# The order of VectorE's input rounding and activation centring in the feed-forward loop

**Profile.** The page is one execution under the profiler, slowest core; times in us unless marked ns, Lnnn a source line. Parts: engine busy times, 40 slices in busy tenths (PEclk is TensorE's granted clock), DMA queues, the critical chain, the costliest instruction groups (busy, mean ns, idle before and its releaser), DMA issues. The chain is left out here.

```text
span 1175.3 us, 24889 instructions
## 1 busy us (share of the span) xinstructions
PE 1053.3 (90%) x9168; PEld 781.5 (66%) x9247; DVE 889.5 (76%) x1610; ACT 696.2 (59%) x1135; POOL 605.2 (51%) x637
## 2 busy tenths in 40 slices
PE   5899997689997999878999989798898799999995
PEld 5777776534343667456777766596665788888883
DVE  5589998889999887667888888588747555655638
ACT  4565772777777645467888876395354344544530
POOL 4444446345656223357888887303785255555510
PEclk9999998899999999879999989658989899999998
DMA  8573531878777223222222220384796477678878
GB/s 309 176 256 116 163 106 43 163 189 206 191 198 197 78 69 114 77 70 55 56 56 56 56 55 2 113 332 173 198 235 233 153 243 243 233 245 280 315 270 301
DMA packets 133819, 194.63 MB, mean 166 GB/s; under 512 B 68102, under 2 KB 70316, under 8 KB 132904
## 3 DMA queue, kind: packets, MB, share of 16 engines
q1 hardware_dynamic: 117368, 149.45, 41.8%
q0 software_dynamic: 8544, 24.68, 6.6%
q10 hardware_dynamic: 7792, 18.96, 5.3%
HBM read 127.47 MB, written 44.48 MB: 146 GB/s over the span
## 5 line engine op out<-in xcount | busy, mean ns | idle before, releaser
L470 PE MATMUL ps_y<-kv,toep 128*128 128x288 f32 x640 | 156.5, 407 | 4.6 <-DMA toep<-taps_padded 2.3
L470 PEld LDWEIGHTS ps_y<-kv,toep 128*128 128x128 f32 x640 | 121.1, 190 | 39.4 <-DMA toep<-taps_padded 3.9
L1672 POOL TENSOR_TENSOR vw<-at_pf,kw 128x1024 bf16<-128x1024 f32 x64 | 136.6, 2134 | 2.7 <-ACT kw L1732 2.7
L164 POOL TENSOR_TENSOR kv<-kx 128x1024 f32<-128x1024 f32 x32 | 60.6, 1895 | 85.6 <-DVE outT L524 35.4
L2658 POOL DMA_INDIRECT expert_results<-e_yo,target x47 | 70.0, 1489 | 56.0 <-ACT e_yo L2705 56.0
L1728 ACT ACTIVATE at_pf<-ps_st 128x1024 f32<-128x1024 f32 x64 | 65.5, 1024 | 40.5 <-PE ps_st L1868 37.9
L1779 DVE TENSOR_REDUCE at_negmax<-ps_s 128x4 f32<-128x1024 f32 x64 | 78.4, 1225 | 2.4 <-PE ps_s L1829 0.5
L1148 PEld LDWEIGHTS ps_eg<-e_xT,e_w 128*128 128x128 bf16 x1128 | 69.0, 100 | 14.6 <-DVE e_w L2759 2.2
L1148 PE MATMUL ps_eg<-e_xT,e_w 128*128 128x128 bf16 x1128 | 73.1, 223 | 3.6 <-DVE e_xT L2766 3.6
L1101 PE MATMUL ps_fH<-w1T,f_qaT 128*128 128x512 bf16 x256 | 64.4, 396 | 11.1 <-ACT f_h L1006 8.9
L2759 DVE COPY e_w<-expert_weights 128x4096 bf16 x47 | 57.7, 1227 | 18.5 <-issue 18.5
(11 more groups left out here) (443 smaller groups left out, 3082.5 us busy)
## 6 DMA issues: line engine op xcount, KB each, us to landing
e_parts<-down_parts SPq DMA_DIRECT2D x47, 512.0 KB
w_raw<-in_L_ffn_w ACTq DMA_DIRECT2D x32, 512.0 KB, 4.2
toep<-taps_padded SPq DMA_DIRECT2D x32, 256.0 KB, 3.7
f_draw<-in_L_ffn_rw SPq DMA_DIRECT2D x16, 512.0 KB, 4.5
down_parts<-f_dparts SPq DMA_DIRECT2D x16, 512.0 KB, 2.9
expert_weights<-expert_results SPq DMA_DIRECT2D x16, 512.0 KB, 10.6
x_res<-in_x SPq DMA_DIRECT2D x4, 1024.0 KB
c_in<-in_ctx SPq DMA_DIRECT2D x4, 1024.0 KB
```

The costliest lines, as they stand in the source:

```text
L164: pool.tensor_tensor(pairs[:, :, :, 0:HD0], x[:, :, 0:HD0].unsqueeze(2).broadcast_to([P, ROWS_N, WIDE, HD0]), sliding_rows(x, 0, 1, WIDE), ...
L470: last = pe.matmul(y[:, l * B:(l + 1) * B, :, WIDE - 1:], toep[h % 2][:, (DC - 1 - l + m) * P:(DC - l + m) * P], kv[h % 2][:, m * B:(m + 1 ...
L1672: pool.tensor_tensor(pl[u % 4][:, :, :, :], pf[u % 2][:, :, :, :], ph[u % 4][:, :, :, :], ALU.subtract)\
```

**Starting point.**

- median of 3 runs: 1173.6 us (1171.22 to 1178.27)
- the profiled execution: its own time, its span: 1177.06 us, 1175.3 us
- busy in the stretch 252 to 300 us (48 us): VectorE, TensorE, ScalarE, GpSimd: 46.15, 44.83, 38.01, 29.59 us
- granted TensorE clock in that stretch: 1.00
- `centre` passes (L919) start in two steps of the loop: 290.87 and 299.52 us
- shortest, median and longest of the first rounding pass (L605), ns: 517, 883, 1581
- shortest, median and longest of the second rounding pass (L606), ns: 427, 1380, 1387
- idle of `square` (ScalarE) until `centre` in the stage: 22.0 us in 13 waits

**Reference program.**

```python
def _activation_quant(x):
    scale = 127.0 / jnp.clip(jnp.max(jnp.abs(x), axis=-1, keepdims=True), EPS_ACT)
    return jnp.clip(jnp.round(x * scale), -128, 127) / scale
def _bitlinear(x, w, b):
    xn = _layer_norm(x)
    xq = _activation_quant(xn)
    wq = _weight_quant(w)
    return jnp.einsum('bsd,fd->bsf', xq, wq) + b
h = _bitlinear(x, w1, b1)          # 512 -> 2048
h = jax.nn.gelu(h, approximate=False)
return _bitlinear(h, w2, b2)       # 2048 -> 512
```

**Change tried.** In steps -2 and -1 nothing moves. From step 0 to step 12, `quantise_x(n + 3)` stands right behind `centre(n + 1)` in VectorE's program. The other engines' programs are the same.

```diff
             def step(n, p):
-                if runs(n + 3) and not (known(n) and n == -3):
+                if known(n) and -3 < n < 0:
                     quantise_x(n + 3, 1 - p)
                 if known(n) and n == -2:
                     other_variances()
...
                 if runs(n + 1):
                     centre(n + 1, 1 - p)
+                if runs(n + 3) and not (known(n) and n < 0):
+                    quantise_x(n + 3, 1 - p)
                 if known(n) and n == NT:
                     low_of_batch()
                     low_of_keys(0)
```

**Predicted.** The prediction took VectorE to bound the feed-forward loop, with a step of 8.65 us. A loop gain of 0 to 2 us and a step 0 loss of about 0.5 summed to -2 to +0.5 us; it forecast 1172.8 us, between 1167.5 and 1177.5.

**After the run.** Change in run time: -0.34%.

| | before | after |
|---|---|---|
| median, us (9 runs each) | 1173.49 (1169.3 to 1178.27) | 1168.7 (1166.78 to 1171.48) |
| ratio after/before, 95% interval | | 0.9966 (0.9949 to 0.9982) |
| the profiled execution: its time, its span, us | 1177.06, 1175.3 | 1167.62, 1165.9 |
| VectorE, GpSimd busy in the whole span, us | 889.5, 605.2 | 889.3, 614.5 |
| feed-forward, from the first reduction of the activation (VectorE) to the first product of the keys (TensorE), us | 142.6 (241.7 to 384.3) | 140.5 (240.4 to 380.9) |

The ratio is worth 4.0 us (2.1 to 6.0). The two profiled executions differ by 9.4 us, far more: that of before was 3.6 us above its median. By stages, the trace of after is 1.3 us ahead where the feed-forward begins, 3.4 us where it ends, and 6 us more are gained behind it, where the instructions are the same.

The account below looks back on a forecast made before the run.

Parts of the forecast that it names:

- sum of -2 to +0.5 us: Whole kernel: loop gain of 0 to 2 us over 13 steps, with about 0.5 us of delay at step 0.
- VectorE bounds the loop, and ScalarE's earlier start gains nothing: Loop: VectorE busy 46.15 of 48 us; ScalarE no longer idling up to 1.8 us stays off the path.
- The holds add up to the same: Loop: centring held 0.2 to 0.4 us, rounding passes held as before; holds again 1.2 to 1.4 us a step.
- sum of 1.35 us a step: Two rounding passes before: 0.92 and 1.38 us against 0.52 and 0.43 at their shortest; the difference is waiting for GpSimd.
- The loop gains 0 to 0.15 us a step: Loop, with holds summing to 1.2 to 1.4 us again: 0 to 2 us gained over 13 steps.
- Step 0 loses 0.5 us, as the rounding no longer fills a wait for the Gelu: Step 0: rounding filled VectorE's wait, which lasted 1.48 us more; moved behind it, it delays what follows about 0.5 us.
- The centring might wait for the Gelu each step: Loop, strongest slow side: margin 0.25 to 0.4 us; if missed by 0.4 us in 13 steps, 1179 us.

**Why the prediction was right in direction and too small in size.**

**What the runs show.** The kernel became 4.0 us faster (ratio 0.9966, 0.9949 to 0.9982), in a second set 3.3 us (0.9972, 0.995 to 0.9994). The trace shows 1.8 to 2.1 us of it in the feed-forward, 142.6 us before against 140.5 and 140.8 after. The main cause is there: a step of the loop went from 8.65 to 8.46 us. VectorE's first held pass of a step cannot finish before GpSimd's weight split ends, and from that end to the rounding of the activation, which starts GpSimd's next round, VectorE needs 3.54 us instead of 3.72. That holds in steps with and without the loop's turn (a turn does two steps, so every second step has it). What left this stretch is the short instruction ahead of the centring (0.24 us). The forecast of 0.8 us (1172.8 us, with a range on both sides of the time before) hardly named a direction, and its sum of -2 to +0.5 us reached no further than half of the 4.0 us measured. That the time lies within the range is owed to the range being wider than the sum.

**VectorE bounds the loop, and ScalarE's earlier start gains nothing: right, but only half of the bound.** The prediction took VectorE as what sets the step, and ScalarE's idle time as worth nothing. VectorE was busy 46.15 of 48 us, yet 1.3 us of one step in two, and 1.0 us of the other, was a hold: GpSimd's round is the other half of the cycle. With the bias addition left out and the weight split's subtraction made a second cast, in the old order, the stage took 12.0 us less and the two rounding passes 0.55 and 0.43 us instead of 0.92 and 1.38. The page on SBUF of the Trainium skill ("SBUF — State Buffer", section "Who interferes with whom") says that a VectorE pass in a two-port mode and a GpSimd instruction exclude each other for a whole instruction, and that a tensor_reduce takes no part in it. The traces agree: each held pass ended 0.3 us behind a GpSimd instruction, or 1.1 us behind it for the longer centring pass, and the tensor_reduce, which has GpSimd's cast beside it in each step, took 2.27 to 2.29 us throughout. The records of the two engines overlap by some 0.2 us where one frees the other, so a recorded end stands for the release only to that much. ScalarE's earlier start did gain once: near the start of the stage GpSimd waited for the sum of squares in one step (0.20 us before, nothing after).

```profile
260.41 0.55 POOL L1051 TENSOR_TENSOR f_sc<-f_sc,pow_half 128x1 f32<-128x1 f32 x1 [0.20 <-ACT f_sc L1015]
```

That is a row of the kernel before. From one rounding of the activation to the next it took 8.90 us there, and 8.46 in the kernel after.

**The holds add up to the same: right.** The prediction had the passes wait as long as before, only others of them. Before, the first rounding pass was held 0.38 us in one step of two (0.04 in the other) and the second 0.95; after, the centring is held 0.33 in one step of two (0.01 in the other) and the first rounding pass 0.95. The prediction put 0.2 to 0.4 on the centring. Its sum of 1.35 us a step took the row of one step for all of them.

**The loop gains 0 to 0.15 us a step: the step that failed.** It measured 0.17 to 0.20 in eleven of the 12 steps and 0.44 in the one named above, 2.5 us in all; less the 0.4 us of step 0 that is the stage's 2.1. The prediction summed durations and holds, and left out where the short instruction of the centring (0.24 us, the mean) stands. Before, it lay behind the release by the split, in the stretch that sets the step; now it lies in front of it, and the rest of the stretch grew by only 0.06 us (3.72 - 0.24 = 3.48, now 3.54).

What made room for it ahead of the release differs. In one step of two it took up time in which the pass behind it is held anyway. In the step with the loop's turn VectorE's first pass was held for no more than 0.04 us, and the room came from the empty time ahead of the first of VectorE's instructions, which shrank from 0.40 to 0.24 us (from 0.06 to nothing in the other steps). With 0.40 us of it the centring would have been ready only some 0.06 us ahead of the split's end (an estimate, 0.22 less 0.16), where a pass that was ready 0.11 us ahead lost its turn to the addition in another kernel.

The runs bound these two terms, but isolate neither. With only the mean moved ahead of the rounding passes, steps took 8.67 to 8.69 us: the addition then went first at the split's end, and both rounding passes followed it. That kernel also put 0.28 us of waiting between the mean and the held pass, so it is no clean test of the mean. Without the bias addition and with a cast for the subtraction, both orders had a stage of 130.6 us, but there TensorE was busy without a gap and set the steps of 7.78 us. Ahead of that the new order's steps were shorter by 0.06 to 0.16 us (7.16 and 7.25 us against 7.31, 7.50 against 7.66) though no pass was held. So the shorter empty time is worth something by itself where VectorE alone sets the step. That the order mean, centring, addition, rounding shortens the held stretch is read from the traces.

**Step 0 loses 0.5 us, as the rounding no longer fills a wait for the Gelu: right, 0.4.** VectorE waited 2.40 us for the Gelu instead of 1.48, and reached the rounding of the activation 2.37 us after the start of the centring's short instruction instead of 1.98.

**The centring might wait for the Gelu each step: it did not.** The margin is 0.2 us, under the 0.25 to 0.4 that were estimated; with the bias addition left out and a cast for the subtraction, in the new order, the wait came, 0.52 us in each step from 296 us on.

**The other 2 us stay open.** Stages behind the feed-forward took 784.1 us before and 784.8 and 785.0 us after, so no trace shows a gain there. The new order with one more pass of 2.3 us, its stage at 142.2 us, was still at 0.9981 (0.9964 to 0.9998) of before; the kernel with the mean alone ahead, its stage 1.4 us longer than before, at 0.9984 (0.9969 to 1.0). An unchanged copy of before came to 1.0003 (0.9988 to 1.0018). The first two lie under what their stages allow, but each interval reaches some 2 us to either side. The later stages, of equal instructions, ranged from 781.2 to 786.0 us beside the 791.0 of the longest execution. That scatter of single executions is as large as what is unexplained; no run here tells it from a small effect of timing on the later stages.

**What to carry to other kernels.**

Where a pass is held by another engine, its own duration doesn't price a move: measure from the event that frees it to the next event that starts the other engine's round, and see which instructions lie in that stretch. Short instructions moved ahead of the release are free only if the held pass is still waiting when the release comes. And first price the hold itself: here its removal brought 12 us of the stage, six times what the reordering gained, before TensorE became the bound. A test that removes a hold says something of the order only while no other engine sets the step: check that in its trace.

**What was unexpected of the hardware.**

Which of two waiting instructions ran at the split's end differed by small offsets. The centring queued 0.53 us ahead of that end (295.00 against 295.53) ran before the addition; a rounding pass queued 0.11 us ahead of it (296.46 against 296.57, the addition's record starting at 296.51) did not, and took 1.62 us. In all loop steps of the kernels before and after, the pass that ran first was ready 0.2 to 0.7 us ahead of the split's recorded end; with the mean alone ahead, passes ready from 0.11 us ahead of it to 0.19 us behind it came second. "SBUF — State Buffer" of the Trainium skill, in the section "Who interferes with whom", says that the order of issue decides who blocks; here the pass's record starts 0.05 us ahead of the addition's and the addition still went first, a difference so near to the records' overlap that it neither confirms nor refutes the rule.

The transposing DMA of the rounded input landed 2.4 us after its issue in the kernel after (median of 15), against 3.8 before. It is issued 2.1 us behind the end of the issue of a 512 KB load now (273.13 against 271.00 us), and was issued 0.9 us behind it before (299.39 against 298.51). That may be the reason; no run tests it. In the stretch 252 to 300 us TensorE was busy 44.83 us before and 46.05 after, so it had slack in both, and nothing in the traces puts a gain down to the earlier landing.
